# Second-layer bias by VectorE instead of TensorE in a two-layer conditional linear kernel

**Profiler page.** The page is one execution under the profiler, slowest core; times in us unless marked ns, Lnnn a source line. Parts: engine busy times, 40 slices in busy tenths (PEclk is TensorE's granted clock), DMA queues, the critical chain, the costliest instruction groups (busy, mean ns, idle before and its releaser), DMA issues.

```text
span 53.4 us, 1192 instructions
## 1 busy us (share of the span) xinstructions
PE 49.3 (92%) x413; PEld 34.0 (64%) x413; DVE 24.3 (46%) x61; ACT 25.9 (49%) x47; POOL 1.0 (2%) x8
## 2 busy tenths in 40 slices
PE   2999999997999999999999999999999999999900
PEld 1767878585657667666665866659766676676500
DVE  2700251648815346354463733633665344945330
ACT  0730445474479973817654491057920089570000
POOL 4300000000000000000000000000000000000000
PEclk9999999999999999999999999999999999999999
DMA  0499999999999999999999999999930001405342
GB/s 0 82 335 348 350 359 384 410 383 377 369 377 370 382 380 386 367 369 380 380 375 387 371 374 384 387 384 381 368 114 12 12 0 49 147 0 196 123 172 98
DMA packets 10168, 14.84 MB, mean 278 GB/s; under 512 B 866, under 2 KB 5042, under 8 KB 10162
## 3 DMA queue, kind: packets, MB, share of 16 engines
q1 hardware_dynamic: 10064, 14.68, 77.5%
q10 hardware_dynamic: 98, 0.08, 0.6%
HBM read 12.67 MB, written 2.10 MB: 277 GB/s over the span
## 4 chain that ended last, share of the span: by engine, by line
PE 70%; DMA 13%; SPq 9%; issue 2%; DVE 1%
PE ps_prod L420 26%; PE ps_prod L451 26%; DMA w_all<-in_w 13%; PE ps_xT L396 6%; PE ps_x1T L430 6%; PE ps_prod L445 4%; SPq L149 3%; SPq L160 3%; PE ps_prod L430 2%; SPq L152 1%; PE ps_prod L396 1%; SPq L143 1%; DVE out_all L321 1%
## 5 line engine op out<-in xcount | busy, mean ns | idle before, releaser
L238 ACT ACTIVATE w_ring<-w_T 128x512 f32 x30 | 16.9, 624 | 11.1 <-PE ps_prod L451 10.4
L451 PE MATMUL ps_prod<-w_ring,x1T_ring 128*64 128x256 f32 x128 | 16.0, 378 | 0.0
L420 PE MATMUL ps_prod<-w_all,xT_ring 128*64 128x256 f32 x128 | 15.4, 384 | 0.4 <-DMA w_all<-in_w 0.4
L420 PEld LDWEIGHTS ps_prod<-w_all,xT_ring 128*64 128x64 f32 x128 | 8.5, 136 | 5.1 <-issue 1.5
L451 PEld LDWEIGHTS ps_prod<-w_ring,x1T_ring 128*64 128x64 f32 x128 | 8.6, 136 | 3.7
L321 DVE TENSOR_TENSOR out_all<-ps_prod,x_ring 128x256 f32<-128x256 f32 x16 | 6.8, 424 | 8.0 <-PE ps_prod L451 8.0
L300 DVE TENSOR_TENSOR x_ring<-ps_prod,x_all 128x256 f32<-128x256 f32 x16 | 6.8, 424 | 7.7 <-PE ps_prod L420 7.7
L211 ACT ACTIVATE xT_ring<-ps_xT 128x512 f32<-128x512 f32 x7 | 4.2, 597 | 6.0 <-PE ps_xT L396 6.0
L396 PE MATMUL ps_xT<-identity,x_all 128*128 128x128 f32 x28 | 5.1, 309 | 0.0
L464 PE MATMUL ps_prod<-warm 128*128 128x256 bf16 x17 | 3.9, 411 | 1.1 <-DVE warm L324 1.1
L396 PEld LDWEIGHTS ps_xT<-identity,x_all 128*128 128x128 f32 x28 | 4.2, 209 | 0.8 <-DMA x_all<-in_x 0.4
(11 more groups left out here) (39 smaller groups left out, 15.6 us busy)
## 6 DMA issues: line engine op xcount, KB each, us to landing
w_all<-in_w SPq DMA_DIRECT2D x32, 256.0 KB, 8.4
x_all<-in_x SPq DMA_DIRECT2D x8, 256.0 KB, 8.4
w_nat<-in_w SPq DMA_DIRECT2D x4, 512.0 KB, 6.1
out<-out_all SPq DMA_DIRECT2D x7, 256.0 KB, 4.1
out<-out_all SPq DMA_DIRECT2D x2, 128.0 KB, 1.7
tables<-in_tables ACTq DMA_DIRECT2D x1, 80.0 KB, 2.9
id_rows<-in_ids ACTq DMA_DIRECT2D x1, 0.2 KB
```

Source lines behind the costliest of these rows:

```text
L238: last = nc.scalar.activation(w1_ring[:, b % 8].rearrange("p k o -> p (k o)"), w1_T[:, bass.ds(subs[b % 8], 1)].rearrange("p a k o -> p (a ...
L420: last = nc.tensor.matmul(ps_prod0[pair % 2][half, 0:D], xT_ring[:, j % 2, k, u, half], w0_all[:, 2 * pair + h, k, :], start=(k == 0), sto ...
L451: last = nc.tensor.matmul(prod1_bank(pair)[half, 0:D], x1T_ring[:, j % 4, k, u, half], w1_ring[:, (2 * pair + h) % 8, k, :], start=False, ...
```

**Timings so far.**

| | before |
|---|---|
| time, median of 3 runs | 55.08 us (54.89 to 55.41) |
| time of the profiled execution | 55.18 us |
| span of the profiled execution | 53.4 us |
| TensorE (PE) busy | 49.3 us, 92% of the span |
| VectorE (DVE) busy | 24.3 us, 46% |
| ScalarE (ACT) busy | 25.9 us, 49% |
| share of the chain that ended last | PE 70%, DMA 13%, DMA issue 9% |
| granted TensorE clock | 1.0 |

**Task.**

```python
# x: (32, 64, 256); w0: (64, 256, 256); b0: (64, 256); w1: (8, 256, 256); b1: (8, 256)
x = x + einsum('bli,bio->blo', x, w0[id0]) + b0[id0][:, None, :]
x = x + einsum('bnh,boh->bno', x, w1[id1]) + b1[id1][:, None, :]
```

**Patch.** The bias sums are still gathered by one product with a one-hot matrix, but in fp32 and so laid out that each partition of a half (64 partitions per sample parity) carries the sums of 16 pairs, repeated four times. VectorE transposes that in 32 by 32 blocks once (`sum_cols`), and for each duo a second 32 by 32 transpose, whose input repeats one column 32 times, writes the sum to all partitions of `out_all` (`spread_sums`). `add_x1` adds x1 of two pairs to it, and `copy_out` adds the product to that. The splitting into bf16 parts, on three engines, and the bias products are gone.

```diff
+            ps_sums = ps_prod0[1][:, D:2 * D]
...
             def copy_out(pair):
                 dve.wait_ge(prod1_done, pair + 1)
+                dve.wait_ge(rest_ready, pair + 1)
                 nc.vector.tensor_tensor(out_all[:, pair, :], prod1_bank(pair)[:, 0:D],
-                                        x1_ring[:, pair % 8, :], ALU.add).then_inc(out_ready, 1)
+                                        out_all[:, pair, :], ALU.add).then_inc(out_ready, 1)
+
+            def spread_sums(j):
+                nc.vector.transpose(
+                    out_all[:, 2 * j:2 * j + 2, :].rearrange("p u (c i) -> p u c i", i=BLOCK),
+                    sum_cols[:, :, 2 * j:2 * j + 2].rearrange("p c u -> p u c").unsqueeze(3)
+                    .to_broadcast([P, 2, BLOCKS, BLOCK])).then_inc(sums_spread, 1)
+
+            def add_x1(j):
+                dve.wait_ge(sums_spread, j + 1)
+                dve.wait_ge(x1_ready, 2 * j + 2)
+                nc.vector.tensor_tensor(out_all[:, 2 * j:2 * j + 2, :], out_all[:, 2 * j:2 * j + 2, :],
+                                        x1_ring[:, 2 * j % 8:2 * j % 8 + 2, :], ALU.add
+                                        ).then_inc(rest_ready, 2)
...
             nc.vector.tensor_copy(b0_cols[:, :, :], ps_b0).then_inc(b0_ready, 1)
+            nc.vector.transpose(sum_cols[:, :, :], ps_sums.rearrange("p (c i) -> p c i", i=BLOCK)
+                                ).then_inc(sums_turned, 1)
             copy_w1T(3)
+            dve.wait_ge(sums_turned, 1)
+            spread_sums(0)
             add_x(0)
...
             copy_x1T_of_pair(1)
+            add_x1(0)
             copy_out(0)
+            spread_sums(1)
             add_x(2)
             add_x(3)
             copy_out(1)
             copy_x1T(1)
+            add_x1(1)
+            spread_sums(2)
             for j in range(2, WIDE_FROM // 2):
                 add_x(2 * j)
                 add_x(2 * j + 1)
                 copy_out(2 * j - 2)
                 copy_out(2 * j - 1)
                 copy_x1T(j)
+                add_x1(j)
+                spread_sums(j + 1)
             for pair in range(WIDE_FROM, WIDE_FROM + 4):
                 add_x(pair)
             copy_out(WIDE_FROM - 2)
             copy_out(WIDE_FROM - 1)
             copy_x1T(DUOS - 4)
             copy_x1T(DUOS - 3)
+            spread_sums(DUOS - 3)
+            add_x1(DUOS - 4)
+            add_x1(DUOS - 3)
             for pair in range(PAIRS - 4, PAIRS):
                 add_x(pair)
             for pair in range(PAIRS - 8, PAIRS - 5):
                 copy_out(pair)
             copy_x1T(DUOS - 2)
             copy_x1T(DUOS - 1)
+            for j in range(DUOS - 2, DUOS):
+                spread_sums(j)
+            for j in range(DUOS - 2, DUOS):
+                add_x1(j)
             for pair in range(PAIRS - 5, PAIRS):
                 copy_out(pair)
...
-                for h in range(2):
-                    half = slice(h * L, (h + 1) * L)
-                    b = 2 * pair + h
-                    nc.tensor.matmul(prod1_bank(pair)[half, 0:D],
-                                     batch_hot[:, b:b + 1].to_broadcast([PARTS * B, L]),
-                                     bias_parts[:, :], start=True, stop=False)
                 for k in range(K):
                     for h in range(2):
                         half = slice(h * L, (h + 1) * L)
                         last = nc.tensor.matmul(prod1_bank(pair)[half, 0:D],
                                                 x1T_ring[:, j % 4, k, u, half],
                                                 w1_ring[:, (2 * pair + h) % 8, k, :],
-                                                start=False, stop=(k == K - 1))
+                                                start=(k == 0), stop=(k == K - 1))
```

More of the change, by code:

```diff
@@ L38, in two_conditional_layers @@
     DUOS = PAIRS // 2
-    PARTS = 3
+    BLOCK = 32
+    BLOCKS = D // BLOCK
     TABLE = tables_in.shape[0]
     W1_LOAD = 2
-    assert 2 * L == P and D == K * P and K == 2 and B == 32 and S == 8 and TABLE <= P
+    assert 2 * L == P and D == K * P and K == 2 and B == 32 and S == 8 and TABLE <= P and PAIRS == BLOCK // 2
     x_pairs = x.rearrange("(j h) l d -> j (h l) d", h=2)
@@ L62, in two_conditional_layers @@
         row_index = sbuf("row_index", [TABLE, 1])
-        hot = sbuf("hot", [TABLE, PARTS, B])
+        hot = sbuf("hot", [TABLE, 2, 4, PAIRS])
         tables = sbuf("tables", [TABLE, D])
         b0_cols = sbuf("b0_cols", [P, K, B])
[L66 to L69, removed]
+        sum_cols = sbuf("sum_cols", [P, BLOCKS, BLOCK])
         warm = sbuf("warm", [P, D], BF16)
@@ L97, in two_conditional_layers @@
         ps_b0 = ps_x1T[:, 0:K * B].rearrange("p (k b) -> p k b", b=B)
-        ps_bias = ps_prod0[1][0:PARTS * B, D:2 * D]
+        ps_sums = ps_prod0[1][:, D:2 * D]
         ps_ids = ps_prod0[0][0:TABLE, 0:B]
@@ L111, in two_conditional_layers @@
         identity_ready = sem("identity_ready")
-        batch_hot_ready = sem("batch_hot_ready")
         ids_floated = sem("ids_floated")
         ids_spread = sem("ids_spread")
-        keep_rest_ready = sem("keep_rest_ready")
         index_ready = sem("index_ready")
@@ L119, in two_conditional_layers @@
         b0_ready = sem("b0_ready")
-        take_off_ready = sem("take_off_ready")
-        bias_cut = sem("bias_cut")
-        bias_rest = sem("bias_rest")
+        sums_turned = sem("sums_turned")
+        sums_spread = sem("sums_spread")
         xT_filled = sem("xT_filled")
@@ L135, in two_conditional_layers @@
         prod1_done = sem("prod1_done")
+        rest_ready = sem("rest_ready")
         out_ready = sem("out_ready")
@@ L218, in copy_w1T @@
                                      COPY).then_inc(w1_by_act, 1)
[L220 to L225, removed]
             def subjects(quad):
@@ L251, in _ @@
             copy_w1T(0)
-            cut_bias(0)
             copy_w1T(2)
-            cut_bias(1)
-            cut_bias(2)
             copy_w1T(4)
@@ L320, in copy_out @@
                 dve.wait_ge(prod1_done, pair + 1)
+                dve.wait_ge(rest_ready, pair + 1)
                 nc.vector.tensor_tensor(out_all[:, pair, :], prod1_bank(pair)[:, 0:D],
-                                        x1_ring[:, pair % 8, :], ALU.add).then_inc(out_ready, 1)
+                                        out_all[:, pair, :], ALU.add).then_inc(out_ready, 1)
[10 more added lines that the diff above has]
+                                        ).then_inc(rest_ready, 2)
             nc.vector.memset(warm[:, :], 0.0).then_inc(warm_zeroed, 1)
             nc.vector.memset(ones_row[:, :], 1.0).then_inc(ones_ready, 1)
[L326 to L335, removed]
             dve.wait_ge(ids_loaded, 16)
             nc.vector.tensor_copy(ids_float[:, :, :], id_rows[:, :, :]).then_inc(ids_floated, 1)
-            for part in range(PARTS):
-                rows = slice(part * B, (part + 1) * B)
-                nc.vector.tensor_copy(batch_hot[rows, :], identity[rows, rows]).then_inc(batch_hot_ready, 1)
             first_subs = first_subjects()
@@ L343, in _ @@
             dve.wait_ge(ids_spread, 1)
-            nc.vector.tensor_scalar(hot[:, :, :], ps_ids.unsqueeze(1).to_broadcast([TABLE, PARTS, B]),
-                                    row_index[:, 0:1], None, ALU.is_equal).then_inc(hot_ready, 1)
+            nc.vector.tensor_scalar(hot[:, :, :, :], ps_ids.rearrange("r (e h) -> r h e", h=2).unsqueeze(2)
+                                    .to_broadcast([TABLE, 2, 4, PAIRS]), row_index[:, 0:1], None, ALU.is_equal).then_inc(hot_ready, 1)
             copy_w1T(1)
@@ L479, in _ @@
             pe.wait_ge(hot_ready, 1)
-            nc.tensor.matmul(ps_bias, hot[:, :, :].rearrange("r a b -> r (a b)"), tables[:, :],
+            nc.tensor.matmul(ps_sums, hot[:, :, :, :].rearrange("r h a e -> r (h a e)"), tables[:, :],
                              start=True, stop=True)
@@ L483, in _ @@
                 last = nc.tensor.matmul(ps_b0[:, k, :], tables[0:C, k * P:(k + 1) * P],
-                                        hot[0:C, 0, :], start=True, stop=True)
+                                        hot[0:C, :, 0, :].rearrange("r h e -> r e h"), start=True, stop=True)
             last.then_inc(bias_gathered, 1)
@@ L487, in _ @@
                 transpose_w1(s)
-            pe.wait_ge(take_off_ready, PARTS - 1)
-            take_part_off(0)
             multiply_w0(0)
-            take_part_off(1)
             for s in range(4, 6):
@@ L497, in _ @@
                 transpose_w1(s)
-            pe.wait_ge(bias_cut, PARTS)
             multiply_w0(1)
             transpose_x(1)
-            pe.wait_ge(batch_hot_ready, PARTS)
             multiply_w1(0)
```

**Predicted.** TensorE was taken to set the end from 13.2 us: -2.0 us for removed bias products, +1.2 and +1.9 us for two waits, sum +1.1 us, giving 56.2 us, between 55.1 and 56.9.

**Outcome.** New time over old: 1.0435, so slower.

| | before | after |
|---|---|---|
| time, median of 6 runs | 55.28 us (54.89 to 55.73) | 57.43 us (57.02 to 58.0) |
| ratio to before, undisturbed runs, 95% interval | | 1.0435 (1.0382 to 1.0489) |
| profiled execution: time / span | 55.18 / 53.4 us | 58.0 / 56.2 us |
| TensorE busy | 49.3 us (92%) | 48.5 us (86%) |
| VectorE busy | 24.3 us (46%) | 32.5 us (58%) |

The change makes the kernel slower by 2.15 us between the medians. Ratios leave out runs over 1.5% above the fastest of their kernel, and the profiled execution after is such a run, at a granted clock of 1.0. In it the weight transfer for pair 1 came late (TensorE starts that product at 13.95 us against 13.21 before), so stretches are compared from that product on.

What follows compares the result with a forecast made beforehand.

Steps and rivals of the forecast that it cites:

- The price of the new operations: VectorE, per duo: one spreading transpose and one wide add at 0.60 us each, 9.6 us in all.
- rival pace of 0.35 us: VectorE's transposes and adds run near 0.35 us each, giving 54.4 us; chance of faster by over 1% 0.14.
- The two waits: TensorE waits for VectorE: 1.2 us among the last four first-layer products, 1.9 us before pair 13's second-layer product.
- the new work fits into VectorE's idle time in the steady part: VectorE's steady part: added transposes and adds fit its idle time, so no wait was counted there.
- The saving on TensorE: Bias products ahead of 16 second-layer products removed: 14 x 0.11 + 2 x 0.23 = 2.0 us.
- The start: Before 13.2 us the chain waits for a weight transfer, so removing the bias splitting is worth nothing.

Runs made afterwards that it cites:

- both bursts apart: Against the kernel after the change, both groups of new VectorE operations ahead of adds TensorE waits for were moved, same operations; 54.32 us, ratio 0.9864 to before.

**Why the prediction missed, though its direction held.**

The main cause of the slowdown is order, not amount: at two places several of the new VectorE operations stand together ahead of an add that frees a PSUM bank for TensorE. That costs 1.47 us among the last four first-layer products and 2.10 us among the last second-layer products, more than the 1.76 us that the removed bias products gave back. With the same operations moved out of both places the kernel took 54.32 us, against 57.43 after the change and 55.16 before in the same runs. With only the first group moved it took 56.10 us, with only the second 55.6 us, and the wait that was not moved stood unchanged in each trace.

The prediction named these two places and forecast slower, 56.2 us, by -2.0 + 1.2 + 1.9 = +1.1 us. Measured were 57.43 us, +2.15, above its range of 55.1 to 56.9. The mechanism was right; three sizes were not: both waits were put too small, a third wait in the steady part was put at nothing, and the saving was put too large. Point by point:

- **The price of the new operations held.** The forecast put a spreading transpose and a wide add (the add of x1 over two pairs) at 0.60 us each in succession. Two transposes took 1.21 us from the start of the first to the next operation, two adds 1.17 us. The rival pace of 0.35 us, near that of two 128x512 fp32 copies within SBUF (0.76 us together before the change), did not show for either. The Trainium skill, in "VectorE: DVE Perf Modes", section "What auto-detection actually checks", says that `tensor_tensor`, as an operation with two sources, reaches at most the mode for 16-bit tensors. The adds here are fp32, and the trace agrees: 0.58 us for 512 elements per partition, against 0.38 us for each of the two copies. "Vector Engine (DVE) Microarchitecture Reference" of the Trainium skill, section 3.8, has the 32 by 32 transpose sustain one element per cycle per lane; the trace agrees in that a transpose of 512 elements (0.61 us) nearly keeps the pace of an fp32 add of 512, repeated columns included.
- **The two waits stood at the right places, but both were put too small.** Forecast were 1.2 and 1.9 us, counted from the moment when the next product wants the bank to the end of the add that frees it. From start to start the products slip by 1.47 and 2.10 us, 0.47 us more in all. The count left out what passes between the end of that add and the start of the product, 0.14 us in each wait (50.68 to 50.82 us in the chain after the change, and as much at the first wait): 0.28 us. It took the starts of the products before the change from the chain, which has them 0.07 us later than TensorE's timeline (38.20 against 38.13 us, 45.77 against 45.70): 0.14 us. And it gave two first-layer products 1.80 us where they take 1.75: 0.05 us. That the trace shows TensorE idle for 1.28 and 1.88 us, close to the forecast, is coincidence. It is another count: the records of two products last 1.95 us where the next product can start after 1.75 us, so the idle time between records shows about 0.2 us less than is lost.
- **That the new work fits into VectorE's idle time in the steady part failed at one place.** By amount it fits, and no wait was put there. But copy, wide add and spreading transpose stand ahead of the x1 adds, so the add of pair 8 starts at 32.10 us, right behind a transpose, 1.47 us after its product started; without the new work it starts 1.13 us after it. It frees the bank for pair 10, and the four first-layer products of pairs 8 to 11 take 3.75 us to the next start where they take 3.51 us without the new work. The stretch from pair 1's to pair 12's first-layer product loses 0.27 us.
- **The saving on TensorE was put too large.** Forecast were 2.0 us, with 0.23 us instead of 0.11 us for the bias products at two places. With all spreading transposes and wide adds left out, the kernel gains 1.76 us over the kernel before, which is 16 times 0.11 us. The longer pieces at the two places hold a start-up that the following product then pays itself: without bias products the first second-layer product has 1.01 us in the chain where it had 0.86, and the last five have 4.49 where they had 4.35. This is 0.24 us of the miss.
- **The sum.** 0.47 + 0.27 + 0.24 us, and 0.03 us in a stretch between, make 1.0 us: the difference between the forecast of +1.1 and the 2.11 us of the traces.
- **The start was left at nothing, and nothing speaks against it.** The work on splitting the bias lay before 13 us. In all six traces pair 1's product waits for its weights; without that work it starts between 12.94 and 13.95 us, with it at 13.21. No run puts that work back alone.

**What to carry to other kernels.**

Work moved from a full engine to one with idle time is paid for by its place in the second engine's order: look at which operation of that engine frees a buffer for the first one, and put nothing ahead of it that can stand behind it. Here the same 69 VectorE instructions took 57.43 us in one order and 54.32 us in another. When a wait is foreseen, add what passes between the end of the operation that frees the buffer and the start of the product (0.14 us here); in the trace, measure the wait from start to start, since the idle time between TensorE's records showed about 0.2 us less. And forecast a saving by the repeated piece (0.11 us) rather than by the longer first one.

**What the runs showed of the hardware that had not been expected.**

A VectorE transpose of 32 by 32 blocks whose input repeats one column 32 times, and which thereby spreads a column over partitions, costs about as much as a plain fp32 add of its size: 0.70 us alone and 0.61 us in succession for 128x512, against 0.68 us and 0.58 us for an fp32 add within SBUF. With both bursts apart VectorE is busy for 62% of the span instead of 46%, and no slowing of the others by this load shows: the transfers ran at 369 to 387 GB/s in the slices from 13 to 37 us, against 367 to 387 GB/s before the change, and the last four first-layer products took 3.51 us in both. TensorE's granted clock stayed at 1.0, the higher of its two levels (2.4 GHz), in every profiled execution, through waits of up to 1.9 us.
